# One scatter-add moved behind the second norm's root in GpSimd's order of work

### What does this kernel compute?

```python
x = x + gnn(layernorm(x), adj)                 # graph attention over 128 nodes, 4 heads
v = layernorm(x)
v1 = v + attention(rmsnorm(v, ln1_w))          # rope, causal, 4 heads
flat = rmsnorm(v1, ln2_w).reshape(-1, C)       # "the second norm": rsqrt(mean(v1*v1) + EPS)
weights = top2(softmax(flat @ router_w.T))     # normalised over the two
for e in range(8):
    out += weights[:, e:e+1] * ((silu(flat @ w1[e].T) * (flat @ w3[e].T)) @ w2[e].T)
return x + v1 + out
```

### Which lines change?

In all three tables (filling, steady, draining) the step `E.s.5` of GpSimd leaves the end of the body, and `F.s.5`, the same scatter-add called from the next body, stands behind or near `T.ms` at its start. In the filling table it stands first, ahead of `F.s.6` and `T.ms`; in the steady and draining tables it stands between `T.ms` and `T.bs`. In the draining table the root of the attention's norm (`M.na`) now follows `E.s.4` directly. No instruction is added or removed.

```diff
 FILLING "pool":
-        F.s.6 T.ms T.bs T.sc.0 T.sc.1 F.s.7 E.s.0 T.sc.2 N.nx T.sc.3 T.sc.4 E.s.1 E.s.2 T.sc.5 G.ot T.sc.6 T.sc.7 E.s.3 M.na E.s.4 E.s.5""".split(),
+        F.s.5 F.s.6 T.ms T.bs T.sc.0 T.sc.1 F.s.7 E.s.0 T.sc.2 N.nx T.sc.3 T.sc.4 E.s.1 E.s.2 T.sc.5 G.ot T.sc.6 T.sc.7 E.s.3 M.na E.s.4""".split(),
 ORDER "pool":
-        T.ms T.bs F.s.6 T.sc.0 F.s.7 E.s.0 T.sc.1 T.sc.2 N.nx T.sc.3 E.s.1 E.s.2 T.sc.4 T.sc.5 G.ot E.s.3 T.sc.6 T.sc.7 M.na E.s.4 E.s.5""".split(),
+        T.ms F.s.5 T.bs F.s.6 T.sc.0 F.s.7 E.s.0 T.sc.1 T.sc.2 N.nx T.sc.3 E.s.1 E.s.2 T.sc.4 T.sc.5 G.ot E.s.3 T.sc.6 T.sc.7 M.na E.s.4""".split(),
 DRAINING "pool":
-        T.ms T.bs T.sc.0 F.s.6 T.sc.1 T.sc.2 N.nx T.sc.3 T.sc.4 F.s.7 E.s.0 T.sc.5 E.s.1 E.s.2 E.s.3 G.ot T.sc.6 T.sc.7 E.s.4 E.s.5 M.na""".split(),
+        T.ms F.s.5 T.bs T.sc.0 F.s.6 T.sc.1 T.sc.2 N.nx T.sc.3 T.sc.4 F.s.7 E.s.0 T.sc.5 E.s.1 E.s.2 E.s.3 G.ot T.sc.6 T.sc.7 E.s.4 M.na""".split(),
```

### Where does the old version spend its time?

How to read it: one execution, slowest core, us unless ns; L and a number is a source line. 1 busy time by engine, 2 the same in 40 slices (tenths; PEclk the granted TensorE clock), 3 DMA queues, 4 the chain that set the end, 5 groups by cost and what they waited for, 6 DMA issues and landing times. The chain is left out here.

```text
span 1636.2 us, 37637 instructions
## 1 busy us (share of the span) xinstructions
PE 1430.2 (87%) x9942; PEld 988.1 (60%) x9942; DVE 1224.5 (75%) x3984; ACT 1136.4 (69%) x4390; POOL 939.9 (57%) x849
## 2 busy tenths in 40 slices
PE   5666889999999999999999999999999998776775
PEld 3344556666666666666666666666666665554554
DVE  4666778888888888888888888888888887555232
ACT  4676667777777778777777788777787775652232
POOL 2133556666666666666666666666666666445333
PEclk9988999999999999999999999999999999998787
DMA  6011123333333233233333333323332332122221
GB/s 176 26 42 42 39 58 65 66 64 68 65 63 61 58 63 65 50 65 64 67 66 64 67 66 62 65 56 63 63 66 50 66 67 53 26 45 49 30 31 23
DMA packets 175630, 95.91 MB, mean 59 GB/s; under 512 B 33173, under 2 KB 171069, under 8 KB 175165
## 3 DMA queue, kind: packets, MB, share of 16 engines
q0 software_dynamic: 46208, 34.51, 14.5%
q1 hardware_dynamic: 128253, 58.79, 13.7%
q10 hardware_dynamic: 960, 0.20, 0.1%
HBM read 41.65 MB, written 43.40 MB: 52 GB/s over the span
## 5 line engine op out<-in xcount | busy, mean ns | idle before, releaser
L485 POOL DMA_INDIRECT out<-ys,xt x264 | 420.6, 1593 | 393.4 <-DMA out<-ys,xt 183.5
L469 POOL DMA_INDIRECT routed<-fx,slot x256 | 265.0, 1035 | 152.0 <-DVE slot L912 78.3
L1193 PE MATMUL bank<-w_s,xT 128*128 x528 | 220.9, 501 | 41.9 <-ACT xT L644 25.8
L1212 PEld LDWEIGHTS bank<-w_s,hsT 128*128 128x128 f32 (+1 forms) x1584 | 216.0, 197 | 53.4 <-ACT hsT L651 27.3
L1212 PE MATMUL bank<-w_s,hsT 128*128 (+1 forms) x1584 | 233.0, 284 | 15.7 <-ACT hsT L651 12.6
L975 DVE SCALAR_TENSOR_TENSOR hg<-sg,bank 128x341 f32<-128x341 f32 x264 | 133.8, 507 | 112.9 <-ACT sg L638 112.2
L587 ACT ACTIVATE p<-ub,nm 128x128 f32<-128x128 f32 x512 | 198.8, 398 | 14.1 <-DVE nm L797 13.9
L1196 PE MATMUL bank<-w_s,xT 128*128 x528 | 201.7, 465 | 0.9 <-DVE hu L983 0.8
L638 ACT ACTIVATE sg<-bank,xt 128x341 f32<-128x341 f32 x264 | 144.1, 546 | 73.9 <-PE bank L1193 73.0
L598 ACT ACTIVATE p<-bank,nm 128x128 f32<-128x128 f32 x512 | 180.5, 367 | 13.4 <-DVE nm L803 11.0
L1018 PE MATMUL bank<-ident,p 128*128 128x128 f32 x1024 | 157.3, 279 | 14.2 <-ACT ogT L618 7.2
(11 more groups left out here) (178 smaller groups left out, 3097.0 us busy)
## 6 DMA issues: line engine op xcount, KB each, us to landing
xt<-routed SPq DMA_DIRECT2D x264, 65.5 KB, 1.8
xT_in<-in_xt SPq DMA_DIRECT2D x32, 256.0 KB
xs<-in_x SPq DMA_DIRECT2D x32, 256.0 KB, 3.3
fx<-fx SPq DMA_DIRECT2D x32, 256.0 KB
out<-bs SPq DMA_DIRECT2D x32, 256.0 KB, 2.5
out<-ys,xt POOLq DMA_INDIRECT x264
routed<-fx,slot POOLq DMA_INDIRECT x256, 2.4
w_s<-in_w SPq DMA_DIRECT2D x2, 1364.0 KB
```

What stands on the lines that cost most here:

```text
L469: pool.indirect_dma_start(routed, bass.IndirectOffsetOnAxis(slot[p][:, i:i + 1], 0), fx[p][:, i // GB, i % GB, :], None).then_inc(S[f"sc{p ...
L485: pool.indirect_dma_start(out_rows, bass.IndirectOffsetOnAxis(xt[r][:, C:C + 1].bitcast(I32), 0), ys[r][:], None, compute_op=ALU.add, **bo ...
L1193: pe.matmul(h1_p[:, 0:HID], xT[q][:], w1_e, start=True, stop=True).then_inc(S["h1"], 1)
L1212: last = pe.matmul(y_p[:, 0:C], hsT[r % 2][0:n, c, :], w2_e[c], start=c == 0, stop=c == 2)
```

### How long did it take before?

| | |
|---|---|
| median of three runs | 1641.29 us |
| profiled execution, its own time | 1638.01 us |
| its span | 1636.2 us |
| TensorE busy | 1430.2 us, 87% of the span |
| VectorE busy | 1224.5 us, 75% |
| ScalarE busy | 1136.4 us, 69% |
| GpSimd busy | 939.9 us, 57% |
| the 264 scatter-adds on GpSimd | 420.6 us busy, 1593 ns each |

### Did it help?

The edit cost 2.7% of the run time.

The changed kernel took 1686.76 us (median of 4 runs, 1681.34 to 1691.5) against 1642.26 us: a ratio of 1.0266, 95% interval 1.0207 to 1.0325. It is 44.5 us slower. Later runs beside the kernel before brought that one's median to 1642.81 us.

The account below looks back on a forecast made before the run. TensorE was taken to bound the steady body; the earlier root gains about 0, later GpSimd steps carry nothing onward, and filling and draining shift a microsecond or two, summing within 3 us of zero: 1641 us, range 1634 to 1649.

Parts of the forecast that it names:

- TensorE is the bound in a steady body: Steady body: TensorE busy 41.92 of 44.00 us, GpSimd 29.02; the change counts only through something TensorE waits for.
- an earlier root gains nothing: Body's start: the sixth scatter-add held the root back by at most 0.2 to 0.3 us, off the path; gain about 0.
- the later sixth and seventh scatter-adds and the loads behind them cost nothing: Steady body: sixth at 840.5, seventh at 844.1 in place of 842.05; tile loads slip some 2 us but are used later.
- The times I had laid out: GpSimd, steady body: root's end near 840.5, sixth scatter-add 840.5 to 842.1, base addition 842.3 to 843.5, seventh at 844.1.
- GpSimd would be back in its old time at the eighth: Eighth scatter-add at 847.7 or later; it already waited for VectorE until 848.35, so nothing carries to the next body.
- the move of the base addition by 1.6 us: GpSimd, body's start: base addition from 842.3 to 843.5, where it began at 840.70 before; no cost in the forecast time.
- the strongest way to a slower kernel: Late tile loads or base addition on VectorE's routing reach TensorE: 0.6 us in some 26 steady bodies, 1657 us; chance 0.16.

### Why was the prediction wrong?

I forecast 1641 us, no change; the kernel took 1686.76 us, 2.7% more. The main cause is a stall of VectorE by GpSimd. The change put the base addition (GpSimd, 128x512, reading two tiles of SBUF) directly behind a scatter-add, an indirect DMA that GpSimd issues. From 0.3 us after that scatter-add's start until the addition's end, VectorE's next instruction with two operands in SBUF stands still: `oh`, a comparison of 128x64 values on the routing path, went from 0.25 us on average to 2.36. With the addition put ahead of the scatter-add again, and all else of the change kept, the kernel took 1643.67 us and `oh` 0.21. With another scatter-add put directly ahead of the addition in the kernel before, and nothing else changed, it took 1673.57 us. With the changed order, but the addition held back until VectorE's routing was through, it took 1647.95 us.

- That TensorE is the bound in a steady body (41.92 of 44.00 us busy) and that only what makes it wait counts: right. In the changed kernel it waits for `ohb`, which VectorE computes right behind `oh` (11.7 us in 22 waits), and for `hT`, which ScalarE copies once VectorE has scaled the logits (12.5 us in 22 waits); both are held back by `oh`.
- That an earlier root gains nothing, since the sixth scatter-add had run in the time in which ScalarE's sums were not ready anyway: right. In the bodies compared the root did not even come earlier: it ended 1.81 us after the last of these sums, against 1.80 before. GpSimd now waits for the sum for 3.7 us a body (91.3 us in 25 bodies), and the kernel that keeps this wait but has the addition ahead of the scatter-add is as fast as the kernel before.
- That the later sixth and seventh scatter-adds and the loads behind them cost nothing: right. With the addition ahead of the sixth scatter-add, both start later still (by 1.1 and 1.2 us in the median, counted from the root's end), and the kernel took 1643.67 us. The times I had laid out held as far as the seventh scatter-add: it began 3.9 us after the sixth, when that had landed, for a forecast of 3.6. That GpSimd would be back in its old time at the eighth did not hold: that one began 11.3 us after the last sum of squares, against 9.4 before, since VectorE's results came later by the stall.
- The step that failed is the move of the base addition by 1.6 us, from ahead of a scatter-add to directly behind one, which the sum put at nothing. I did name it falling on VectorE's routing as the strongest way to a slower kernel, but priced it at 0.6 us a body and 1657 us in all, and gave every outcome slower by over 0.5% a chance of only 0.16. The 0.6 us is about the size of a stall that was there before the change: `d`, a small subtraction ahead of `oh`, took 0.81 us instead of 0.17, since part of an addition of 1.17 us was still to run when `d` came. In its new place the stall covers the rest of the scatter-add as well as the whole addition, 2.4 us more for the instruction that is hit (2.65 us in place of 0.21). The other half of the error is that I looked at when the addition runs and not at what stands ahead of it in GpSimd's queue.
- In the sum: 2.4 us new less 0.64 us that fell away is 1.8 us. Over the three instructions concerned (`d`, `oh`, and `s`, a small sum behind them) the traces show 1.74 us a body, and the body grew by 1.49 us. The steady bodies, of which there are 25, account for 36.7 us. The stretch between the last three roots took 8.1 us more. There the addition stands behind a scatter-add too, and two VectorE instructions took 2.52 and 2.62 us, but the granted clock was also lower (0.94 and 0.87 against 1.00 and 0.97), and what each of the two costs was not taken apart.

The Trainium skill states the conflict itself. Its page "SBUF — State Buffer", section "Who interferes with whom", says: "A DVE instruction with two SBUF inputs contends with a GpSimd instruction that reads SBUF". Of who blocks whom it says: "Issue order, not op shape, decides who blocks." The traces agree in both directions. `oh`, `d`, `s` and `den` (another small step of the routing), with two SBUF inputs each, were held by the addition, while a copy from PSUM and a product with one input in PSUM kept their 0.68 and 0.50 us beside it. And GpSimd's 128x4 preparation of the root took 0.58 us instead of 0.19 where `ub`, a VectorE instruction of 0.69 us with both inputs in SBUF, had come first (819.46 to 820.15 in the changed kernel).

### What carries over to other kernels?

When a GpSimd instruction that reads SBUF is moved, look up what VectorE does beside it, and above all what stands ahead of it in GpSimd's queue: directly behind an indirect DMA it can stop a VectorE instruction with two inputs in SBUF for the rest of GpSimd's time on that DMA too. Here an addition of 1.17 us held VectorE for 0.64 us in one place and 2.4 in another, and not at all where VectorE read PSUM. What VectorE does beside the pair decides: the kernel before has another one in every steady body, the making of a mask of 128x512 values right behind a scatter of tokens. No stall shows there: in 24 bodies it was VectorE's `hg` that ran beside it, which has one of its inputs in PSUM, and it kept its 0.51 us. The sign to look for is a tiny instruction far above its usual length. Before the change it was there already: 0.81 us for a subtraction of 128x32 values that takes 0.17 elsewhere. Such rows are worth looking for before a change is priced, since they show a stall that a new order can lengthen.

### What did the runs show of the hardware that was not expected?

- GpSimd's addition stopped VectorE before it is recorded as running. In the changed kernel `oh` stood still from 821.84, the addition is recorded from 822.60, and the scatter-add ahead of it ended at 823.17. With the scatter-add alone in that place, `oh` took 0.22 us. The starts and ends of GpSimd's records are rough, but VectorE's own record is enough: `oh` stood for 2.4 us longer than usual, beside an addition of 1.17. Whether the addition makes a claim when it is handed over, or part of it has begun beside the scatter-add by then, these times don't tell. That it is a claim at all is inferred from them, and only this one addition was tried as the instruction behind.
- The claim came 0.3 us behind the scatter-add's start, and sharply so: in the changed kernel `d`, begun 0.20 us after it, passed in 0.17 us, and `oh`, begun 0.32 us after it, did not. There are 53 additions directly behind a scatter-add in the changed kernel and in the kernel before with another scatter-add put ahead of the addition. Beside each of them every routing instruction with two SBUF inputs that began up to 0.30 us after the scatter-add passed, and the first to begin behind that, from 0.31 us on, was held. Where the scatter-add began later than `oh`, it was `s`, begun 0.64 us after it, that was held for 2.26 us.
- The root's preparation on GpSimd is the counterpart: it took 0.58 us in all 25 steady bodies after (0.57 to 0.59) and a median of 0.39 before. After the change it begins 0.16 us into VectorE's `ub` each time and ends just behind it.
